# Layer 0's adjacency loaded by column halves, x loaded and centred pair by pair, and a query row spread by two fp32r matmuls

**Profile.** The page is one execution under the profiler, slowest core; times in us unless marked ns, Lnnn a source line. Parts: engine busy times, 40 slices in busy tenths (PEclk is TensorE's granted clock), DMA queues, the critical chain, the costliest instruction groups (busy, mean ns, idle before and its releaser), DMA issues.

```text
span 199.5 us, 3893 instructions; the slowest of 8 cores (198.5 to 199.5 us)
## 1 busy us (share of the span) xinstructions
PE 193.5 (97%) x1559; PEld 186.4 (93%) x1559; DVE 171.3 (86%) x343; ACT 70.6 (35%) x161; POOL 13.3 (7%) x23
## 2 busy tenths in 40 slices
PE   7899999999999999999999999999999999999992
PEld 7899899999999999999999999999999899887892
DVE  0936599999999999999999997867788799999585
ACT  2508290400400304140040040003755894963441
POOL 1150000400000000000000042001111000000000
PEclk9999999999999999999999999999999999999999
DMA  5999449404030120300400000000120011000003
GB/s 149 234 325 333 156 78 335 180 3 105 0 108 0 57 52 0 108 0 0 110 0 0 3 0 0 3 0 0 24 33 14 8 20 15 3 0 0 0 0 105
DMA packets 8304, 12.78 MB, mean 64 GB/s; under 512 B 5152, under 2 KB 5984, under 8 KB 7648
## 3 DMA queue, kind: packets, MB, share of 16 engines
q1 hardware_dynamic: 8064, 12.26, 20.9%
q10 hardware_dynamic: 224, 0.30, 0.4%
HBM read 11.47 MB, written 0.56 MB: 60 GB/s over the span
## 4 chain that ended last, share of the span: by engine, by line
PE 93%; DMA 4%; SPq 1%; issue 0%; DVE 0%; ACT 0%
PE banks L563 58%; PE banks L611 9%; PE banks L663 5%; PE banks L681 4%; DMA fc_t<-in_fc_t 4%; PE banks L725 2%; PE banks L652 2%; PE banks L474 1%; PE banks L475 1%; PE banks L476 1%; PE banks L455 1%; PE banks L461 1%; PE banks L486 1%; PE banks L588 1%; PE banks L581 1%; PE banks L449 1%
## 5 line engine op out<-in xcount | busy, mean ns | idle before, releaser
L563 PE MATMUL banks<-values,ring 128*128 128x129 f32 x1024 | 116.2, 275 | 0.1
L563 PEld LDWEIGHTS banks<-values,ring 128*128 128x128 f32 x1024 | 115.2, 192 | 0.3 <-issue 0.2
L1042 DVE SCALAR_TENSOR_TENSOR ring<-r_row,p_col,adj_t 128x1024 f32<-128x1024 f32 (+2 forms) x72 | 70.6, 1043 | 3.7 <-PE banks L563 3.5
L789 ACT ACTIVATE values<-banks,v_scale 128x128 f32<-128x128 f32 x48 | 13.0, 381 | 31.3 <-PE banks L476 31.3
L1065 DVE SCALAR_TENSOR_TENSOR y<-banks,rden,y 128x128 f32<-128x128 f32 x64 | 17.6, 343 | 0.4
L1042 DVE SCALAR_TENSOR_TENSOR ring<-banks,p_col,adj_t 128x512 f32<-128x512 f32 (+1 forms) x17 | 10.9, 712 | 2.7 <-DMA adj_t<-in_adj_t 2.2
L731 ACT ACTIVATE values<-v_col 128x8 f32<-128x8 f32 x8 | 1.4, 212 | 32.7 <-PE banks L476 32.1
L1166 DVE TENSOR_TENSOR ring<-ring,adj_t 128x1024 f32<-128x1024 f32 x8 | 9.8, 1220 | 0.5 <-ACT ring L909 0.5
L731 ACT ACTIVATE kern_hi_tiles<-ring 128x1024 fp32r<-128x1024 f32 x8 | 8.5, 1060 | 4.3 <-DVE ring L1166 4.2
L1175 DVE TENSOR_TENSOR kern_lo_tiles<-ring,kern_hi_tiles 128x1024 fp32r<-128x1024 f32 x8 | 9.8, 1220 | 0.0
L611 PE MATMUL banks<-conv_hi 128*128 128x256 f32 (+1 forms) x34 | 8.4, 285 | 0.0
(11 more groups left out here) (218 smaller groups left out, 270.1 us busy)
## 6 DMA issues: line engine op xcount, KB each, us to landing
adj_t<-in_adj_t SPq DMA_DIRECT2D x4, 1024.0 KB, 14.4
r_row<-r_rows SPq DMA_DIRECT2D x7, 512.0 KB, 4.9
layer<-in_raw SPq DMA_DIRECT2D x1, 1472.0 KB, 11.1
fc_t<-in_fc_t SPq DMA_DIRECT2D x2, 256.0 KB, 6.3
out_t<-ring SPq DMA_DIRECT2D x4, 128.0 KB, 1.8
fp<-in_fp SPq DMA_DIRECT2D x1, 384.0 KB, 8.6
late<-in_late SPq DMA_DIRECT2D x1, 368.0 KB, 11.6
ring<-x_blocks SPq DMA_DIRECT2D x16, 20.0 KB, 1.9
```

Source lines behind the costliest of these rows:

```text
L563: last = pe.matmul(o_block(j, i), block(scores, first + i), values[h % 4][:, t, :], start=(t == 0 and i % 3 == 0), stop=(t == T - 1), skip ...
L789: act.activation(values[h % 4][:, t, 0:D], slot_b[:, (2 * i + h % 2) * D:(2 * i + h % 2 + 1) * D], ACT.Copy, scale=v_scale[:, t, h:h + 1]) ...
L1042: last = dve.scalar_tensor_tensor(out=ring[:, tile_slot(j, t), span], in0=rows[:, span.start - cols.start:span.stop - cols.start], scalar= ...
```

**Old kernel.**

| | before |
|---|---|
| median of 3 runs | 201.1 us (200.82 to 201.2) |
| the profiled execution's own time | 201.25 us |
| its span, slowest core | 199.5 us (cores 198.5 to 199.5) |
| TensorE busy | 193.5 us, 97% |
| VectorE busy | 171.3 us, 86% |
| ScalarE busy | 70.6 us, 35% |
| chain that ended last, by engine | PE 93%, DMA 4% |
| TensorE busy, 36.2 us to the end | 159.6 of 163.3 us |
| longest wait of ScalarE between 20 and 23.2 us | 3.2 us, for TensorE's L527 |

**Task.**

```python
# x: (8, 1024, 128), adj: (8, 1024, 1024) of 0/1, float32
h = maximum(layernorm(x), 0)
x = x + gnn(h, adj)           # layer 0: graph attention, 8 heads
h = maximum(layernorm(x), 0)
x = x + second(h)             # layer 1: 17-tap convolution, distance kernel, GRU gates

def gnn(feats, adj_mat):
    feat_proj = (feats @ fc_w + fc_b).reshape(bs, n, 8, 128).transpose(0, 2, 1, 3)
    logits = (feat_proj @ q_w + q_b) + swap(feat_proj @ k_w + k_b)
    masked = leaky_relu(logits + (1 - adj_mat) * -1e9, 0.01)
    out = softmax(masked) @ feat_proj          # then heads joined
    return sigmoid(out @ fp_w + fp_b + feats)
```

**Patch.**

- The adjacency is still loaded as four transfers of 1 MB, but a transfer is now 4 tiles by 512 columns and not 2 tiles by 1024: first the left columns of all tiles, then the right ones. The first job (queries 0 to 511) waits for the two left ones only, the second job for the two right ones.
- The row r of queries 512 to 1023 of head 0 was spread by 4 float32 products with the identity. Now ScalarE and VectorE split the column into a high and a low fp32r part, ScalarE makes diagonal matrices of both (8 ACTIVATEs of 128x128), and TensorE multiplies ones with them: two fp32r matmuls of 512 columns. They stand ahead of tile 6 of the first job, where the 4 products stood ahead of tile 4.
- x comes in four loads of 2 tiles and not two of 4, two each on the queues of SyncE and ScalarE; sum, shift and centring go pair by pair, and each pair is turned on its own.
- The dummy matmuls at the start are 12 + 2 and not 16 + 2; a small load of biases stands behind the adjacency; a group of turns in layer 1 is moved by two products.

```diff
@@ -41,7 +41,7 @@
 SLOPE = 0.01
 HALF_C = math.exp(30.0)
 HALF_SPAN = (1.0 - SLOPE) / 2
-WARM_UP = (16, 2)
+WARM_UP = (12, 2)
 RING = 16
 R_ROWS = 2
 
@@ -313,6 +317,9 @@
         def half(buf, i):
             return buf[:, i * HALF:(i + 1) * HALF]
 
+        def half_of_tiles(buf, tiles, i):
+            return buf[:, tiles, i * HALF:(i + 1) * HALF]
+
         def tile_slot(j, t):
             return (T * j + t) % RING
 
@@ -326,6 +333,7 @@
             return [slice(c, d) for c, d in zip(cuts, cuts[1:])]
 
         LN_PARTS = (((0, 4), (4, T)), PARTS)
+        X_PARTS = tuple((t, t + 2) for t in range(0, T, 2))
 
         EARLY_DIST_STEPS, DIST_STEPS = (65, 70), (2, 10, 24, 36, 52)
         DIST_AHEAD = len(EARLY_DIST_STEPS) + len(DIST_STEPS)
@@ -339,22 +347,24 @@
         blk = ctx.enter_context(nc.Block())
 
         def load_x(eng, part):
-            span = slice(*LN_PARTS[0][part])
+            span = slice(*X_PARTS[part])
             eng.dma_start(x_in[:, span, :], x[:, span, :]).then_inc(x_loaded[part], 16)
 
         @blk.sync
         def _(sp):
             load_x(sp, 0)
+            load_x(sp, 2)
             sp.dma_start(vecs[:, 0:VEC_FIRST], vecs_in[:, 0:VEC_FIRST]).then_inc(vecs_loaded[0], 16)
             fc_cols, fp_cols = (buf.rearrange("p h d -> p (h d)") for buf in (fc_t, fp))
             sp.dma_start(half(fc_cols, 0), half(fc_t_in, 0)).then_inc(fc_loaded[0], 16)
             sp.dma_start(fp_cols[:, 0:2 * D], fp_in[:, 0:2 * D]).then_inc(fp_loaded[0], 16)
             sp.dma_start(half(fc_cols, 1), half(fc_t_in, 1)).then_inc(fc_loaded[1], 16)
             sp.dma_start(fp_cols[:, 2 * D:], fp_in[:, 2 * D:]).then_inc(fp_loaded[1], 16)
+            for i in range(2):
+                for k in range(2):
+                    tiles = slice(k * T // 2, (k + 1) * T // 2)
+                    sp.dma_start(half_of_tiles(adj_t, tiles, i), half_of_tiles(adj_t_in, tiles, i)).then_inc(adj_loaded[2 * i + k], 16)
             sp.dma_start(vecs[:, VEC_FIRST + P:], vecs_in[:, VEC_FIRST:]).then_inc(vecs_loaded[1], 16)
-            for i in range(T // 2):
-                sp.dma_start(adj_t[:, 2 * i:2 * i + 2, :], adj_t_in[:, 2 * i:2 * i + 2, :]).then_inc(adj_loaded[i], 16)
-
 
             sp.wait_ge(r_stored, 16)
             for h in range(1, H):
@@ -426,11 +436,11 @@
                 pe.matmul(block(slot_b, 0), ones[:, :], ones[:, :], start=True, stop=True)
 
             def turn_h0(pair):
-                part, by_act = pair // 2, pair % 2
-                pe.wait_ge(h0_act_ready if by_act else ln[0]["s_out"], part + 1)
-                for t in (2 * pair, 2 * pair + 1):
+                pe.wait_ge(ln[0]["s_out"], pair + 1)
+                pe.wait_ge(h0_act_ready, pair + 1)
+                for t in range(*X_PARTS[pair]):
                     last = pe.transpose(block(slot_b, t), h0[:, t, :], ident)
-                if by_act:
+                if pair % 2 == 1:
                     last.then_inc(h0_turned, 1)
 
             def score_bias():
@@ -476,15 +486,17 @@
                     last = pe.matmul(slot, block(h0_lo, t), w_val_hi[:, cols], start=False, stop=True)
                 last.then_inc(z_ready, 1)
 
-            def spread_rows(i):
-
+            def spread_first_rows():
                 pe.wait_ge(r_col_ready, 1)
-                if i == 1:
-                    pe.wait_ge(values_ready, T)
                 for t in range(T // 2):
-                    column = r_col[:, 0, i * T // 2 + t:i * T // 2 + t + 1]
-                    last = pe.matmul(block(r0_ps[i], t), column.to_broadcast([P, P]), ident, start=True, stop=True)
+                    last = pe.matmul(block(r0_ps[0], t), r_col[:, 0, t:t + 1].to_broadcast([P, P]), ident, start=True, stop=True)
                 last.then_inc(r0_product, 1)
+
+            def spread_last_rows():
+                pe.wait_ge(values_ready, T)
+                pe.wait_ge(diag_ready, 1)
+                pe.matmul(r0_ps[1], ones_r[:, :], diag_hi, start=True, stop=False)
+                pe.matmul(r0_ps[1], ones_r[:, :], diag_lo, start=False, stop=True).then_inc(r0_product, 1)
 
             def score_weights(part):
                 pe.wait_ge(fc_loaded[part], 16)
@@ -517,7 +529,7 @@
             second_values(4, 5, 6, 7)
             pe.wait_ge(w_rest_ready, 1)
             second_values(0)
-            spread_rows(0)
+            spread_first_rows()
             second_values(1, 2, 3)
             pe.wait_ge(w_rest_ready, 2)
 
@@ -567,7 +579,7 @@
             for j in range(len(JOBS)):
                 h = JOBS[j][0]
                 if h == 0:
-                    attend(j, {4: [turn_query_rows, lambda: spread_rows(1)]} if j == 0 else {})
+                    attend(j, {4: [turn_query_rows], 6: [spread_last_rows]} if j == 0 else {})
                     continue
                 if h == 4:
                     pe.wait_ge(b_out_ready, 1)
@@ -701,7 +713,7 @@
             pe.wait_ge(pads_ready, 1)
             pe.wait_ge(head_added, JOBS_DONE[1])
             side = {40: [lambda: turn_h1(1)], 47: [lambda: messages(1)], 49: [lambda: turn_features(0)],
-                    51: [lambda: first_conv(1)], 54: [lambda: turn_features(1)]}
+                    51: [lambda: first_conv(1)], 56: [lambda: turn_features(1)]}
             side |= {n: [lambda m=m: distances(m)] for m, n in enumerate(EARLY_DIST_STEPS)}
             convolve(0, side)
             pe.wait_ge(conv_filled, 2)
@@ -731,8 +743,9 @@
                 return act.activation(dst, src, ACT.Copy)
 
             load_x(act, 1)
-
-            for part, (a, b) in enumerate(LN_PARTS[0]):
+            load_x(act, 3)
+
+            for part, (a, b) in enumerate(X_PARTS):
                 act.wait_ge(ln_shift_ready, part + 1)
                 for t in range((a + b) // 2, b):
                     last = act.activation(h0[:, t, :], x_in[:, t, :], ACT.Identity, bias=ln_shift[:, t:t + 1])
@@ -769,6 +782,9 @@
                 for t in range(T):
                     if h == 1 and t == 0:
                         act.wait_ge(z_ready, 2)
+                    if h == 0 and t == 1:
+                        copy(r0_hi[:, :], r_col[:, 0, T // 2:T]).then_inc(r0_hi_ready, 1)
+                        copy(ones_r[:, :], ones[:, :])
                     if h == 0 and t == 3:
                         query_columns(2, slice(1, H))
                     if t == 0:
@@ -795,16 +811,26 @@
                 act.wait_ge(r_turned_read, 1)
                 act.dma_start(r_dram.rearrange("h (t n) -> (h t) n", t=T), r_turned_sb[:, :]).then_inc(r_stored, 16)
 
+            def diagonals():
+                for cols, buf in ((r0_hi, diag_hi), (r0_lo, diag_lo)):
+                    if buf is diag_lo:
+                        act.wait_ge(r0_split, 1)
+                    for t in range(T // 2):
+                        last = act.activation(block(buf, t), ident, ACT.Copy, scale=cols[:, t:t + 1].bitcast(F32))
+                last.then_inc(diag_ready, 1)
+
             scale_values(0)
+            diagonals()
             store_query_rows()
             scale_values(1)
+            act.wait_ge(r0_product, 2)
             copy(h0_hi, h0_t[:, :]).then_inc(h0_hi_ready, 1)
             for k in range(-1, H - 2):
                 if k >= 0:
                     scale_pair(k)
                 else:
-                    act.wait_ge(ln[0]["s_out"], 2)
-                    act.wait_ge(h0_act_ready, 2)
+                    act.wait_ge(ln[0]["s_out"], 4)
+                    act.wait_ge(h0_act_ready, 4)
                     act.wait_ge(ln[0]["s_rstd"], 2)
                     for t in range(T):
                         last = act.activation(y[:, t, :], h0[:, t, :], ACT.Relu, scale=ln[0]["rstd"][:, t:t + 1])
@@ -957,7 +983,7 @@
                 last.then_inc(s["s_out"], 1)
 
             def centre(part):
-                a, b = LN_PARTS[0][part]
+                a, b = X_PARTS[part]
                 dve.wait_ge(x_loaded[part], 16)
                 dve.tensor_reduce(x_sum[:, a:b], x_in[:, a:b, :], AX.X, ALU.add).then_inc(x_summed, 1)
                 dve.wait_ge(x_summed, part + 1)
@@ -967,8 +993,8 @@
                     last = dve.tensor_scalar(h0[:, t, :], x_in[:, t, :], ln_shift[:, t:t + 1], None, ALU.add)
                 last.then_inc(ln[0]["s_out"], 1)
 
-            centre(0)
-            centre(1)
+            for part in range(len(X_PARTS)):
+                centre(part)
             dve.wait_ge(consts_ready, 1)
             dve.wait_ge(vecs_loaded[0], 16)
             dve.tensor_scalar(kq_sum_rep[:, :], ones[:, :], vec("kq_w")[:, 0:1], vec("kq_w")[:, 1:2], ALU.mult, ALU.add)\
@@ -1030,8 +1056,8 @@
                 elif JOB_OF_HEAD[h] == j:
                     dve.wait_ge(r_loaded[h % R_ROWS], 16 * ((h - 1) // R_ROWS + 1))
                 for t in range(T):
-                    if j == 0 and t % 2 == 0:
-                        dve.wait_ge(adj_loaded[t // 2], 16)
+                    if h == 0 and t % (T // 2) == 0:
```

(13 more changed lines are left out.)

**Estimate beforehand.** TensorE was taken to bound the kernel once it has weights (93% of the chain), with the second half of fc_t setting the start. Plus 0.2, minus 0.28, minus 0.64 gave about minus 0.7 us: 200.4 us, range 199.6 to 201.3.

**Effect.** New time over old: 1.0083, so slower.

| | before | after |
|---|---|---|
| median | 201.08 us (10 runs, 200.82 to 201.22) | 203.25 us (10 runs, 201.5 to 205.48) |
| ratio | | 1.0083, 95% interval 1.0063 to 1.0104 |
| spans of the 8 cores, profiled execution | 198.5 to 199.5 us | 198.2 to 201.0 us |

The kernel became slower, and its runs spread over 4 us where they had spread over 0.4 us.

The account below looks back on a forecast made before the run.

Parts of the forecast that it names:

- the price of the start: Ahead of the weights: the extra x load delays the issue of fc_t, costing plus 0.2 us, within 0 to 0.45.
- the strongest way to the slower side: Smaller pieces and later issue land fc_t 1.5 us later, giving 201.9 us; slower by over 0.2% had chance 0.13.
- buys nothing: At the start: centring and turning x end before fc_t lands, so pairs only add fixed VectorE costs that fit its slack.
- Minus 0.64 us for the spread: Row spread in head 0: four float32 products of 1.09 us become two fp32r matmuls of about 0.45 us.
- Minus 0.28 us for the adjacency: First job: loading left columns first removes TensorE's 0.28 us stand at the adjacency of tiles 4 and 5.
- ScalarE's diagonals are free: Making the diagonals for the spread falls into ScalarE's 3.2 us wait and costs nothing.

**Why the prediction was wrong.**

**The main cause of the outcome** is TensorE's clock at the start. Four dummies fewer, x handled earlier, and one more x issue ahead of fc_t leave TensorE idle while it waits for weights, and on some cores its granted clock then falls to the lower level (1.2 GHz) for some us. In the profiled execution of the changed kernel this struck two cores: the 16 score instructions took 3.79 and 3.90 us and not 2.23, and these cores ended at 201.0 and 200.6 us, the other six at 198.2 to 199.7. The time is that of the slowest core, and eight of ten executions had at least one such core. Making only fc_t late in the kernel before took it from 201.61 to 205.08 us with three fallen cores in the trace; filling the same wait with six dummies brought 202.96 us and no fallen core, though fc_t landed no earlier (10.79 us in the mean of the cores, 10.46 without the fill). That shows idle time as what lets the clock fall. How often each kernel had a fallen core (clock below 0.995), and the median over the executions of the longest span among its other cores:

| kernel | executions with a fallen core | longest span of the other cores |
|---|---|---|
| before, measured beside the later kernels | 4 of 59 | 199.6 us |
| changed | 8 of 10 | 199.55 us |
| changed, dummies put back | 4 of 10 | 199.95 us |
| changed, x loads put back | 3 of 9 | 199.3 us |
| changed, both put back | 1 of 10 | 200.05 us |
| changed, adjacency loads put back | 6 of 10 | 199.8 us |
| changed, wait for fc_t filled with four dummies | 0 of 10 | 200.75 us |
| before, dummies cut | 1 of 10 | 200.05 us |
| before, fc_t late | 4 of 4 | 199.9 us |
| before, fc_t late and the wait filled with six | 0 of 9 | 200.7 us |

The falls are most of the loss and not all of it. The two executions of the changed kernel without a fallen core took 201.50 and 201.78 us, against at most 201.22 us for the ten of before, so 0.4 to 0.7 us of the 2.2 us between the medians comes with every clock up. What causes that part is not shown.

**The step that failed** is the price of the start: plus 0.2 us, within 0 to 0.45, for fc_t landing a little later. What was missing is that the idle time has a price of its own, in clock: 1.6 us on a core that falls for a short stretch, and spans of 203.0 us in the median on those that fall for longer. The lateness itself was too small as well. On the core that the prediction had read, fc_t landed at 10.15 us and 10.09 before, but in the mean of the eight cores at 9.68 us and 8.87 before, and on one at 10.92 us and 8.67 before. With full clocks little of that would show: the scores started at 11.19 us in the mean, 10.94 before, so 0.25 us later. The removed dummies were not weighed at all. Nor was the strongest way to the slower side the one that came: it had fc_t 1.5 us later, and not a slower TensorE behind it.

**One core was read for eight.** The prediction took the chain of the slowest core, where fc_t set the start. On five of the eight cores before, TensorE worked from the dummies up to the scores without a wait for fc_t; there the dummies set the pace and kept it busy. The question for a time that is a maximum is what the change does to the worst core.

**Handling x pair by pair "buys nothing"** was half right. It bought nothing and was not harmless: with only the x loads put back, fc_t landed at 8.71 us in the mean of the cores, and with only the dummies put back at 9.87. With only the dummies put back the ratio to before was 1.0040 (1.0019 to 1.0060), with only the x loads put back 1.0030 (0.9996 to 1.0064), with both 1.0022 (0.9992 to 1.0052), against 1.0083 with the change. The first three intervals overlap each other, so how the loss divides between the two parts stays open; that each alone still leaves fallen cores is seen in the counts above.

**Minus 0.64 us for the spread** held for its own two instructions and not for the kernel. They took 0.46 us where the four products had taken 1.09 us. But on the cores where TensorE had no long wait, the way from the first attention product to the first of the third job came down only from 17.41 to 17.11 us. Of the missing 0.33 us, 0.19 is in the 16 products ahead of the spread, which took 1.98 us where 16 take 1.79 at the pace of those behind; the rest is at the start of the third job. Why is not shown.

**Minus 0.28 us for the adjacency** failed. TensorE had stood at that place for 0.28 and 0.40 us on two of the eight cores, and it stood there for 0.47 and 0.50 us on two after. It was taken that 1 MB lands at the same pace whatever its pieces. With rows of 2 KB and not 8 KB the DMA engines moved 258 GB/s from 10 to 19 us in the mean of the cores, and 325 GB/s once the old loads were put back; the landing went from 14.4 to 18.1 us behind the issue. VectorE waited for the left columns on three cores, and on one of them for the right ones as well; there the low part of the value weights, which VectorE writes behind the second job, came 0.53 us too late for TensorE. From the first attention product to the first of the third job (head 1) it was on average 17.60 us on the eight cores before and 17.52 us after. So of 0.92 us forecast for spread and adjacency 0.08 us came, on average. The slow landing does not explain all of it: with the old loads put back in the changed kernel the average was 17.70 us. The Trainium skill, "DMA: Bandwidth & Descriptors", section "Specifications", puts the smallest transfer for line rate at 512 B; the rows here are larger and still lost a fifth of the rate, and the measurement decides.

**ScalarE's diagonals are free** held: it made them while TensorE was in the first job, and on all eight cores the spread's two instructions follow the products ahead of them without a wait.

**What to carry to other kernels.**

A wait at the start of a kernel can have two prices, its length and the clock behind it; before dummies are cut, or loads split ahead of the first weights, look on every core at how long TensorE would stand, and count fallen cores over several executions, since one trace may hold none. Where the time is the slowest of several cores, read all of them: a loss that strikes one core in five costs almost every run. When loads are cut another way so that the first half comes sooner, count the contiguous bytes of a row, since rows of a quarter of the length cost a fifth of the rate here.

**What was not expected of the hardware.**

- Idle stretches of about 1 to 2 us were enough for a fall to half clock, and not on every core: one core that waited 1.46 us for fc_t kept its clock (span 199.7 us), another was busy for only 3.52 us from 5 to 10 us and kept it too (199.1 us), while one with waits of 0.39 and 1.08 us lost it (201.0 us).
- The cores that fell are among those that were done with the dummies early. With fc_t made late in the kernel before, the last 25 dummy instructions took 3.20 to 3.53 us on the three fallen cores and 4.20 to 4.73 us on the five others; with the change, the last 17 took 2.55 and 2.73 us on the two fallen cores, and 3.78 us on the one that waited 1.46 us and kept its clock. A core that is done with them early also waits longer for the same data. Whether this decides which core falls is not shown: with the change, a core with 2.92 us kept its clock behind a wait of 1.48 us.
- The small store of the query rows (32 KB) took 1.8 to 2.0 us to land before, and 3.0 to 5.0 us on the eight cores with the adjacency in 2 KB rows; with the old adjacency loads put back it took 1.8 us again. The row of the next head then came late, and VectorE waited 0.62 us for it on the slowest core.
- Dummies can make a kernel faster and slower at once: four of them in the wait for fc_t kept every clock at 0.996 or more, and delayed the scores on cores where fc_t was already there, for a ratio of 1.0058 to before.
